# Turning half of the third query chunk's attention weights by VectorE and transfers

**Profiler page.** The page is one execution under the profiler, slowest core; times in us unless marked ns, Lnnn a source line. Parts: engine busy times, 40 slices in busy tenths (PEclk is TensorE's granted clock), DMA queues, the critical chain, the costliest instruction groups (busy, mean ns, idle before and its releaser), DMA issues.

```text
span 1072.0 us, 26949 instructions
## 1 busy us (share of the span) xinstructions
PE 1036.0 (97%) x8345; PEld 844.3 (79%) x8346; DVE 838.0 (78%) x2610; ACT 827.8 (77%) x2040; POOL 682.6 (64%) x900
## 2 busy tenths in 40 slices
PE   8999999999999999999999999999899999999992
PEld 4777777777777777777777777777688999999991
DVE  7888889888878888888888889889747665456694
ACT  5888888887888888888888888788866667866660
POOL 4654555774677577477657755774766677666662
PEclk9999999999999999999999999999999999999996
DMA  7676666766776677577757766787832432222555
GB/s 212 174 210 189 177 193 173 215 191 170 201 214 181 172 231 198 161 191 221 202 161 216 211 176 178 193 246 246 292 103 70 152 89 84 83 74 79 181 171 157
DMA packets 135193, 188.61 MB, mean 176 GB/s; under 512 B 18600, under 2 KB 108465, under 8 KB 135057
## 3 DMA queue, kind: packets, MB, share of 16 engines
q1 hardware_dynamic: 126352, 170.01, 56.0%
q0 software_dynamic: 8704, 16.93, 4.7%
HBM read 100.52 MB, written 87.39 MB: 175 GB/s over the span
## 4 chain that ended last, share of the span: by engine, by line
PE 79%; DMA 7%; DVE 6%; issue 2%; ACT 2%; POOL 2%; SPq 1%; DVEq 0%; POOLq 0%; ACTq 0%
PE bank L1542 14%; PE bank L1724 12%; PE bank L1611 9%; PE bank L1556 9%; PE bank L1595 8%; PE bank L1622 4%; PE bank L1493 3%; DMA pt_d<-pt_dram 3%; PE bank L1495 3%; PE bank L1494 3%; PE bank L1708 3%; PE bank L1710 3%; PE bank L1709 3%; DVE shared L1226 2%; DMA pt_dram<-turned 2%
## 5 line engine op out<-in xcount | busy, mean ns | idle before, releaser
L973 POOL TENSOR_SCALAR shared<-shared,rinv 128x512 f32<-128x512 f32 x512 | 350.3, 695 | 246.7 <-DVE rinv L1232 244.9
L1041 ACT ACTIVATE shared<-shared,nmax 128x512 f32<-128x512 f32 x512 | 368.6, 733 | 73.6 <-DVE nmax L1226 73.6
L1226 DVE CUSTOM_DVE_ANT_0 shared<-bank,shared 128x512 f32<-128x512 f32 x512 | 330.1, 682 | 87.9 <-issue 33.6
L1008 POOL DMA_INDIRECT y_dram<-yb,home x144 | 157.1, 1091 | 78.3 <-issue 57.5
L1248 DVE STREAM_TRANSPOSE turned<-shared 128x512 f32<-128x512 f32 x248 | 160.9, 687 | 0.0
L1047 ACT ACTIVATE pt_e<-bank 128x512 f32<-128x512 f32 x256 | 144.8, 595 | 19.1 <-PE bank L1556 18.9
L393 POOL DMA_INDIRECT xs_dram<-copies,slot x128 | 134.5, 1051 | 39.1 <-issue 25.2
L1724 PE MATMUL bank<-shared,act_h 128*128 x1152 | 141.8, 277 | 1.2 <-DVE yb L1391 0.9
L1724 PEld LDWEIGHTS bank<-shared,act_h 128*128 128x128 f32 x1152 | 135.9, 193 | 2.0 <-issue 1.7
L1556 PE MATMUL bank<-idn,shared 128*128 128x128 f32 x1024 | 136.8, 276 | 0.5 <-DVE nmax L1226 0.5
L1556 PEld LDWEIGHTS bank<-idn,shared 128*128 128x128 f32 x1024 | 112.8, 141 | 23.9 <-issue 15.5
(11 more groups left out here) (229 smaller groups left out, 1870.7 us busy)
## 6 DMA issues: line engine op xcount, KB each, us to landing
pt_dram<-turned SPq DMA_DIRECT2D x496, 128.0 KB, 2.4
pt_d<-pt_dram SPq DMA_DIRECT2D x124, 512.0 KB
xb<-xs_dram SPq DMA_DIRECT2D x64, 130.0 KB, 2.2
shared<-in_experts SPq DMA_DIRECT2D x16, 514.0 KB
yk_sb<-y_dram SPq DMA_DIRECT2D x32, 256.0 KB, 5.9
shared<-roll_dram SPq DMA_DIRECT2D x4, 768.0 KB, 9.0
y_dram<-yb,home POOLq DMA_INDIRECT x144
xs_dram<-pad_sb SPq DMA_DIRECT2D x17, 130.0 KB, 2.4
```

Source lines behind the costliest of these rows:

```text
L973: pool.tensor_scalar(tile, tile, rinv[:, 2 * v + hh:2 * v + hh + 1], 1.0, ALU.mult, ALU.mult)\
L1008: pool.indirect_dma_start(y_dram, bass.IndirectOffsetOnAxis(ap=home[:, j, c:c + 1], axis=0), yb[:, j, c, :], None, bounds_check=last_row, ...
L1041: act.activation(prob[:, v, hh, :], prob[:, v, hh, :], ACT.Exp, bias=nmax[:, n:n + 1], scale=-1.0, accum_out=rsum[:, n:n + 1]).then_inc(ex ...
L1226: dve.tensor_tensor_reduce(prob[:, v, hh, :], score_bank(v, hh)[:], strips[:, 2 * i + hh, v * P:v * P + S], -1.0, BIG, ALU.add, ALU.min, n ...
```

**Starting point.**

| | before |
|---|---|
| median of 3 runs | 1074.29 us (1071.83 to 1075.69) |
| the profiled execution | 1073.92 us, its span 1072.0 us |
| mean granted TensorE clock | 0.989 of full speed |
| TensorE matmul busy | 1036.0 us (97%) |
| TensorE weight load busy | 844.3 us (79%) |
| VectorE busy | 838.0 us (78%) |
| ScalarE busy | 827.8 us (77%) |
| GpSimd busy | 682.6 us (64%) |
| transfers | 188.61 MB, mean 176 GB/s |
| chain of work that ended last | TensorE 79%, DMA 7%, VectorE 6% |

**Task.**

```python
def _L0_attn_ref(hidden_states, Wq, Wk, Wv, Wo, rel_bias):
    ...
    q = split_heads(hidden_states @ Wq)
    k = split_heads(hidden_states @ Wk)
    v = split_heads(hidden_states @ Wv)
    scores = jnp.einsum('bhqd,bhkd->bhqk', q, k)
    scores = scores + compute_bias(rel_bias, S, S)
    attn = jax.nn.softmax(scores, axis=-1)
    ctx = jnp.einsum('bhqk,bhkd->bhqd', attn, v)
    ctx = ctx.transpose(0, 2, 1, 3).reshape(B, S, N_HEADS * D_KV)
    return ctx @ Wo
...
x = x + _L0_attn_ref(_layernorm(x, axis=-1), L0_attn_Wq, L0_attn_Wk, L0_attn_Wv, L0_attn_Wo, L0_attn_rel_bias)
x = x + _L0_ffn_ref(_layernorm(x, axis=-1), ...)
```

**Patch.** Two of the four key chunks of query chunk 2 are turned by VectorE (into a new buffer `turned_x`) and by transfers, in pairs 1 to 61; TensorE and ScalarE turn the other two. VectorE's reciprocal for chunk 2 comes ahead of its transposes of chunk 1, and the new transposes come last in its step. The buffers `pt_d` and `pt_e` become one, `pt`, and the DRAM buffer another layout. A query chunk is written in one transfer of 512 KB where four of 128 KB were; the reads are four, each of 32 partitions for both chunks (2 KB pieces where they were 4 KB), and four more for the new part, whose pieces are 512 bytes, written and read. The weighing of chunks 2 and 3 is split: its two TensorE-turned key chunks come first, then `weigh_early`, then `weigh_third` with the other two. The descriptor space of GpSimd's transfers is set to 8192.

```diff
     NEAR = 3 * P
     FAR = (STRIP - NEAR) // 2
     VW = 2 * P
+    PART = H * DH // TC
+    assert PART == VW
     TILES = 2 * TC
     CHUNKS = NPR * TILES
     VISITS = NPR * TC
     BK = P // TC
+    TURN = TC * 2 * BK
+    KEYS = 2
+    RUN = 2 * TURN + KEYS * 2 * BK
     BC = 2
     BLK = BC * P
     REGION = T + BLK
...
         rsum = sb("rsum", [P, TILES], stack=attn)
         rinv = sb("rinv", [P, TILES], stack=attn)
         turned = sb("turned", [P, 2, TC, TC, 2, BK], stack=attn)
-        pt_d = sb("pt_d", [P, 2, TC, TC, 2, BK], stack=attn)
-        pt_e = sb("pt_e", [P, 2, TC, 2 * P], stack=attn)
+        turned_x = sb("turned_x", [P, TC, KEYS, 2, BK], stack=attn)
+        pt = sb("pt", [P, TC, TC, TC, 2, BK], stack=attn)
         ctxt = sb("ctxt", [P, S], stack=attn)
 
 
-        stage = [turned[:, n].rearrange("p k j h r -> p (k j h r)") for n in range(2)]
-        stage.append(pt_e[:].rearrange("p h j q -> p (h j q)")[:, 0:H * DH])
+        stage = [turned[:, n].rearrange("p k j h r -> p k (j h r)") for n in range(2)]
+        stage.append(pt[:, :, 2].rearrange("p a j h r -> p a (j h r)"))
         scratch = shared[:, AHEAD + H * STRIP:]
         onehot_sb = scratch[0:NBUCKET, 0:ROLL].rearrange("p (a m) -> p a m", a=2)
         roll_sb = scratch[0:H, ROLL:2 * ROLL].rearrange("p (a m) -> p a m", a=2)
...
 
         aside_bank, far_bank = banks[4], banks[5]
         values_bank, queries_bank, keys_bank = banks[5], banks[1], banks[2]
+
+        def in_squares(b, i):
+
+            return 0 < b * NPR + i < NB * NPR - 2
+
+        def turned_keys(b, i, v):
+
+            return KEYS if v == 2 and in_squares(b, i) else 0
 
         def score_bank(v, hh):
             return banks[(2 * v + hh) % (TILES - 1)]
...
                 for v in range(2):
                     sp.wait_ge(tr_rdy, 4 * n + 2 * v + 2)
                     if n >= 3:
-                        sp.wait_ge(pt_rd[v], 16 * (n - 2))
-                    for a in range(TC):
-                        sp.dma_start(pt_dram[n % 2, v].rearrange("(k c) a e -> a c k e", k=TC)[a],
-                                     turned[a * BK:(a + 1) * BK, v].rearrange("c k j h r -> c k (j h r)")).then_inc(pt_wr[v], 16)
+                        sp.wait_ge(pt_rd, READS * (n - 2))
+                    sp.dma_start(pt_dram[n % 2].rearrange("a c k e -> (a c) k e")[:, :, v * TURN:(v + 1) * TURN],
+                                 turned[:, v].rearrange("p k j h r -> p k (j h r)")).then_inc(pt_wr[v], 16)
                     if v == 0 and (b, i) == (LAST, NPR - 2):
                         last_experts()
+                if in_squares(b, i):
+                    sp.wait_ge(third_rdy, 2 * n)
+                    if n >= 3:
+                        sp.wait_ge(third_rd, READS * (n - 2))
+                    sp.dma_start(pt_dram[n % 2].rearrange("a c k e -> (a c) k e")[:, :, 2 * TURN:RUN],
+                                 turned_x[:].rearrange("p k j h r -> p k (j h r)")).then_inc(third_wr, 16)
                 if n:
                     sp.wait_ge(c_rdy, n)
                 for v in range(2):
-                    sp.wait_ge(pt_wr[v], 64 * n)
-                    sp.dma_start(pt_d[:, v].rearrange("p a j h r -> p (a j h r)"),
-                                 pt_dram[n % 2, v].rearrange("p a e -> p (a e)")).then_inc(pt_rd[v], 16)
-                    if v == 0 and (b, i) == (LAST, NPR - 2):
-                        first_rows()
+                    sp.wait_ge(pt_wr[v], 16 * n)
+                for k in range(TC):
+                    sp.dma_start(pt[k * BK:(k + 1) * BK, :, 0:2].rearrange("c a v j h r -> c a (v j h r)"),
+                                 pt_dram[n % 2, :, :, k, 0:2 * TURN].rearrange("a c e -> c a e")).then_inc(pt_rd, 16)
+                if (b, i) == (LAST, NPR - 2):
+                    first_rows()
+                if in_squares(b, i):
+                    sp.wait_ge(third_wr, 16 * n)
+                    for k in range(TC):
+                        sp.dma_start(pt[k * BK:(k + 1) * BK, :, 2, 0:KEYS].rearrange("c a j h r -> c a (j h r)"),
+                                     pt_dram[n % 2, :, :, k, 2 * TURN:RUN].rearrange("a c e -> c a e")).then_inc(third_rd, 16)
 
             def free_to(b, i):
 
...
             def weights_t(b, i, v, hh):
 
                 act.wait_ge(t_rdy, (b * NPR + i) * 4 + 2 * (v - 2) + hh + 1)
-                act.activation(pt_e[:, hh, :, (v - 2) * P:(v - 1) * P], weights_bank(b, i, v, hh)[:].rearrange("p (j q) -> p j q", j=TC),
-                               ACT.Copy)\
+                keys = slice(turned_keys(b, i, v), TC)
+                act.activation(pt[:, :, v, keys, hh, :].rearrange("p a j r -> p j a r"),
+                               weights_bank(b, i, v, hh)[:].rearrange("p (j a r) -> p j a r", j=TC, a=TC)[:, keys], ACT.Copy)\
                     .then_inc(pt_cp, 1)
 
             def context(b, i):
...
                 n = 2 * v + hh
                 if v >= 2 and hh == 0 and (b, i) != (0, 0):
                     dve.wait_ge(t_rdy, (b * NPR + i - 1) * 4 + 2 * (v - 2) + 2)
+                    if v == 2 and in_squares(*before(b, i, 1)):
+                        dve.wait_ge(third_rdy, 2 * (b * NPR + i - 1))
                 if v < 2 and hh == 0 and (b, i) != (0, 0):
                     dve.wait_ge(tr_rdy, (b * NPR + i - 1) * 4 + 2 * v + 2)
                 dve.wait_ge(s_rdy, b * CHUNKS + TILES * i + n + 1)
...
                     dve.transpose(turned[:, v, :, :, hh, :].rearrange("p k j r -> p j k r"),
                                   prob[:, v, hh, :].rearrange("p (j k c) -> p j k c", k=TC, c=BK)).then_inc(tr_rdy, 1)
 
+            def turn_third(b, i):
+
+                n = b * NPR + i
+                if n >= 2:
+                    dve.wait_ge(third_wr, 16 * (n - 1))
+                for hh in range(2):
+                    dve.wait_ge(norm_rdy, b * CHUNKS + TILES * i + 4 + hh + 1)
+                    if hh == 0:
+                        dve.nop(nofuse=True)
+                    dve.transpose(turned_x[:, :, :, hh, :].rearrange("p k j r -> p j k r"),
+                                  prob[:, 2, hh, 0:KEYS * P].rearrange("p (j k c) -> p j k c", k=TC, c=BK)).then_inc(third_rdy, 1)
+
             def copy_early(v):
 
                 n = LAST * NPR + NPR - 1
-                dve.wait_ge(pt_wr[v], 64 * (n - 1))
+                dve.wait_ge(pt_wr[v], 16 * (n - 1))
                 for hh in range(2):
                     dve.wait_ge(early_rdy, 2 * v + hh + 1)
                     if hh == 0:
...
                     keys_lo(*up, keys_bank)
                 if i == NPR - 2 and b < LAST:
                     tokens_lo(b + 1)
+                reciprocal(b, i, 2)
                 turn_blocks(b, i, 1)
-                reciprocal(b, i, 2)
                 late_extras(b, i)
                 reciprocal(b, i, 3)
+                if in_squares(b, i):
+                    turn_third(b, i)
 
             def drain():
                 turned_lo(0, 0)
...
                     pe.wait_ge(neg_rdy, TILES * (n + 1) + 2 * (v - 2) + hh + 2)
                 else:
                     pe.wait_ge(pt_cp, 4 * n + (hh + 1 if v == 3 else 0))
-                for j in range(TC):
+                for j in range(turned_keys(b, i, v), TC):
                     mm = pe.transpose(weights_bank(b, i, v, hh)[:, j * P:(j + 1) * P], prob[:, v, hh, j * P:(j + 1) * P], idn[:])
                 mm.then_inc(t_rdy, 1)
 
...
                 pe.wait_ge(pt_cp, 4 * n + 4)
                 if n < NB * NPR - 1:
                     pe.wait_ge(neg_rdy, TILES * (n + 1) + TILES - 1)
-                for j in range(TC):
+                weigh_second_half(b, i, range(turned_keys(b, i, 2), TC), True)
+
+            def weigh_third(b, i):
+
+                pe.wait_ge(third_rd, READS * (b * NPR + i))
+                weigh_second_half(b, i, range(KEYS), False).then_inc(c_rdy, 1)
+
+            def weigh_second_half(b, i, chunks, opens):
+
+                for j in chunks:
                     for hh in range(2):
                         col = (i % 2) * P + DH * hh
-                        pe.matmul(ps_a[DH * hh:DH * hh + DH, 2 * P:4 * P], v_sb[:, i // 2 % 2, j, col:col + DH],
-                                  pt_e[:, hh, j, :], start=(j == 0), stop=(j == TC - 1))
+                        mm = pe.matmul(ps_a[DH * hh:DH * hh + DH, 2 * P:4 * P], v_sb[:, i // 2 % 2, j, col:col + DH],
+                                       pt[:, :, 2:4, j, hh, :].rearrange("p a v r -> p v a r"),
+                                       start=(opens and j == chunks[0]), stop=(j == chunks[-1]), skip_group_check=True)
+                return mm
 
             def weigh_early(b, i):
 
                 n = b * NPR + i
                 last = n == NB * NPR - 1
-                src = turned if last else pt_d
+                src = turned[:] if last else pt[:, :, 0:2].rearrange("p a v j h r -> p v a j h r")
                 if last or n == 0:
                     pe.wait_ge(tr_rdy, 4 * (n + 1))
```

(35 more changed lines are left out.)

**Predicted.** TensorE was taken to set the pace, 11.52 us a pair. From 1074 us, 28 us saved on transposes and 9 us given back through VectorE made 1055 us, set at 1056 us for the transfers' risk, range 1044 to 1083.

**After the run.**

| | before | after |
|---|---|---|
| median | 1074.28 us (1071.05 to 1078.28) | 1140.32 us (1132.79 to 1149.08) |
| runs | 10 | 10 |
| profiled execution, its span | 1073.92 us, 1072.0 us | 1146.59 us, 1144.8 us |

What follows compares the result with a forecast made beforehand.

Steps and rivals of the forecast that it cites:

- TensorE gains 28 us: In 61 of 64 pairs TensorE drops four transposes of 0.116 us each: 0.46 us a pair, 28 us in all.
- The pace of 11.52 us: Between the first and last pairs of heads, TensorE sets the pace and pairs follow each other every 11.52 us.
- VectorE gives back a third, 9 us: VectorE's added transposes, late at a pair's end, delay its score pass and the values projection: 0.15 us a pair, 9 us.
- the transfers "should just fit": Transfers through DRAM, a quarter more bytes in smaller pieces, take perhaps 10 to 10.5 us of an 11.06 us pair.
- The way to the other side: Reads landing on only 32 partitions delay the turned weights; a pair takes 11.8 us, 1091 us in all; slower: 0.22.

**Why the prediction was wrong.**

It said 1056 us, range 1044 to 1083, and faster with a chance of 0.68. The kernel took 1140.3 us.

**The main cause.** The turned weights go from VectorE through DRAM back to the weighing, and the weighing has to be over before TensorE starts the scores of the pair after next. That loop spans two pairs. In the changed kernel it takes 26.8 us in the slow stretch shown: 11.6 from the scores to the last transpose, 3.3 for the write, 7.7 from the write's landing until the weighing starts, 4.2 for the weighings. Two pairs took 23.04 us before, in a stretch where TensorE waited for nothing. Over all pairs of the profiled executions a step took 12.97 us where it had taken 11.96, and TensorE waited for the reads 63.4 us in all, where it had waited 5.4. With the transfers of the turned weights and the waits for them left out, and every instruction of the compute engines kept (the weighing then takes what lies in its buffer), the kernel took 1055.75 us, 18.8 us less than the kernel before.

What lengthened the loop can be read from single runs (us; the last two columns are of the profiled execution, from the first pair's scores to the last pair's, and behind those):

| kernel | median | pairs | behind |
|---|---|---|---|
| before | 1074.3 | 753.8 | 303.8 |
| before, first read waits for both writes | 1082.4 | 752.5 | 311.0 |
| before, each read cut in four of 32 partitions | 1077.7 | 753.3 | 306.7 |
| changed, third chunk left with TensorE | 1109.6 | 780.3 | 312.6 |
| changed, transfers cut as before, but both writes first | 1110.2 | 783.0 | 310.4 |
| changed | 1140.3 | 817.0 | 311.2 |

Two steps in it are one edit each. The third chunk, put on top of the transfers' new form, costs 31 us (1109.6 to 1140.3), where it was to bring 19. Of these, 16 us are its own transfers: with those alone left out of the changed kernel it took 1124.5 us. The cut of the transfers, with the third chunk there, costs 30 us (1110.2 to 1140.3). The new form without the third chunk costs 33 us against the kernel before on the same chip. Part of it is the lost head start of the first read, which alone costs 8 us. In the profiled execution those lie behind the last scores, where SyncE loads the last experts' weights between the two writes and both reads now wait for the second; the pairs lost nothing by it.

**The step that TensorE gains 28 us: held in the pair, smaller in the sum.** The four transposes less are 0.44 us a pair in the trace (0.93 to 0.49 us), and the short pairs run at 11.1 us. Over all pairs TensorE's busy time fell by 23 us, from 746.5 to 723.5, in the run without transfers. The pace of 11.52 us that the forecast set out from was that of about half the pairs; the mean was 11.96.

**The step that VectorE gives back a third, 9 us: right in size, but not by its working.** Without transfers the kernel was 18.8 us faster, so 9 of the 28 us did not come. The two transposes of 256 elements take 0.85 us a pair (0.43 each) and not 0.66. But the loss isn't 0.15 us in every pair. TensorE now waits 7.0 us for VectorE's mask of the chosen experts, 1.0 us once in each of seven sequences, and its busy time fell by 5 us less than forecast; against that, the 4.4 us that it had waited for the reads among the pairs of the kernel before are gone. That the sum came out at 9 was partly luck.

**The step that the transfers "should just fit", with "some microseconds" before the weighing needs the reads: this failed.** As a sum of busy time it was nearly right: from 300 to 700 us the queue kept the sixteen engines 80.9% busy, which is 10.6 us for a pair of 13.2 us, and 10 to 10.5 had been forecast. But the sum was the wrong measure. With the reads of the kernel before cut in four the engines' share in the pairs was 0.76 and the pairs lost nothing; with the changed kernel's third chunk left with TensorE the share was 0.72 and they lost 26.5 us. What was to be counted was the way of one pair's weights, link by link. Before, from the transposes' end to the weighing's start there were 9.3 us (407.02 to 416.34), and the second write alone used 3.9 of them (to 410.91). The change shortens the pair by 0.5 us, ties the first read to the second write, puts 512 KB more in the queue and slows the reads. Afterwards the same way took 10.9 us (441.42 to 452.33), and the weighing waited. The price, 66 us plus the gain of 18.8 that did not come, is 85 us, or 1.4 us a pair.

**The way to the other side** (reads on 32 partitions are slow, a pair takes 11.8 us, 1091 us) named a part of it that is likely, but not shown alone. Put alone into the kernel before, that cut cost 3 us and nothing in the pairs, since the slack was there. With the first read gated as well and the rest of the new form, it was 33 to 35 us, and with the third chunk on top 66. The forecast took one lengthened link and left out that several share one slack.

That such reads move less is shown by windows in which the engines mostly read. In the changed kernel and in the kernel before:

```profile
446.10:447.30 1.20, 1.20 (x11) 1.14 (x10) 1.20 (x3) 1.20 (x5) 1.05 (x2) 1.00 0.90 179
447.30:448.50 1.20, 1.20 (x8) 0.69 (x6) 1.20 (x6) 1.20 (x5) 0.52 (x2) 1.00 1.08 261
```

```profile
410.90:412.00 1.10, 1.10 (x13) 1.10 (x12) 1.10 (x3) 1.10 (x4) 1.10 (x3) 1.00 0.97 354
```

The last three numbers are granted clock, share and GB/s. With the engines as busy, reads that land on 32 partitions move 179 to 261 GB/s and those that land on 128 move 354. The Trainium skill, page "SBUF — State Buffer", section "Door 1: The DMA port swizzle", says that partitions 0 to 31 reach only 8 of the 16 ports by which transfers enter the memory, and that a range of 128 reaches all. By that rule the four reads, one behind another, each have half the ports; the trace agrees with it in size, and in that the engines' share stays full while less is moved.

What stays open: the 33 us of the new form without the third chunk were not split further between the landing, the single write, the four issues, the 2 KB pieces, the common buffer `pt`, the moved reciprocal, the descriptor space of GpSimd's transfers and the gated first read. Of the third chunk's 31 us, the 15 that aren't its transfers were not split between VectorE's transposes and the part of the weighing that moved behind the reads. The write itself was hardly slower: 3.3 us to landing for 512 KB in one, where the four of before took 3.9 us from the transposes' end until the read behind them could start.

**What to carry to other kernels.**

Where work moves from a busy engine to a way through DRAM, add up that way link by link (issue, write, the wait between, read, use), divide it by the number of steps it spans, and compare it with the new, shorter step; the engines' and the queues' busy shares don't show it. Slack is shared: two changes that alone cost the pairs nothing were part of one that cost them 26.5 us. Prefer transfers that land on all 128 partitions, start the part that is ready before the rest, and look at the step times in a row, as an alternation can tell how many steps the limiting loop spans. Look at the end of a phase by itself: a loss can sit there alone.

**What the runs showed of the hardware.**

- Reads from DRAM whose outermost dimension had size 4 kept the share of the sixteen engines at 0.26 and moved 91 to 99 GB/s; the kernel took 1594 us. The Trainium skill, page "DMA: Bandwidth & Descriptors", section "Why a DMA increments its semaphore by 16 and not by 1", says that the number of engines is the largest up to 16 that divides the slowest dimension of both sides. By that rule there are four here, and the trace agrees. The same reads with 32 or 128 partitions outermost used all of them.
- The busy share of the transfer engines does not give their rate: 0.90 to 1.08 went with 179 to 261 GB/s when landing on 32 partitions, and 0.97 and 1.05 with 354 and 410 GB/s on 128. In the kernel before, from 408.90 to 410.90 us, with writes from 32 partitions still under way beside the read, a share of 0.98 moved 230 GB/s.
- The wait costs once more behind it. TensorE stood still for the 2.82 us up to 452.37. Then the granted clock was 0.77 to 454.50 us and 0.50, the lower level of 1.2 GHz, to 456.61, and the sixteen matmuls of `weigh_early` took 2.61 us. At 438.25, at a granted clock of 1.00 (2.4 GHz), they took 1.90.

```profile
452.37:454.50 2.13, 2.13 (x16) 1.24 (x16) 0.89 (x2) 0.00 (x0) 1.92 (x3) 0.77 1.05 365
454.50:456.61 2.11, 2.11 (x12) 0.92 (x8) 0.00 (x0) 0.00 (x0) 1.14 (x2) 0.50 0.85 280
```

- A VectorE transpose of half the width cost more than half: 0.43 us for 256 elements, 0.69 us for 512.
